# A normalizing last pass with its stages set further apart and one buffer per chunk

### Which function is being tuned?

```python
# 100000 nodes and 50000 edges, 64 features
agg = zeros.at[src].add(edge_attr); agg = agg.at[dst].add(edge_attr)
x = layernorm(x + relu(concat([x, agg]) @ W1 + b1) @ W2 + b2)
# attention over the edges, four heads: msg of each edge from x[dst], added up at node src
x = layernorm(x + segment_sum(msg, src))       # the last pass does this line's sum over two tensors and the layernorm

def layernorm(x):
    m = mean(x, axis=-1, keepdims=True); v = var(x, axis=-1, keepdims=True)
    return (x - m) / sqrt(v + 1e-5)
```

### What was edited?

The last pass has eight buffers (rows_l) that hold a chunk from its load to its store: it is summed, reduced by its mean and scaled in place, and the next load into the buffer waits for the store of the chunk eight before. The squares go to PSUM, and the small per-row results have four slots in place of two. In one step GpSimd adds f and scales f - 4, VectorE subtracts the mean of f - 1, sums the squares of f - 2 and inverts f - 3, and ScalarE stores f - 5, squares f - 1 and takes the root of f - 2. The operations themselves, their shapes and the bytes moved stay. Here is the diff, with "..." between its parts.

```diff
...
     SPARE = G * P
     JF, CH = J * F, SB // 2
-    assert SB % 4 == 1 and HELD % 8 == 0 and SHARED % 4 == 0
+    assert SB % 4 == 1 and HELD % 16 == 0 and SHARED % 4 == 0
 
 
...
         return 4 * i + off, off % 2
 
+    def at_last(i, off):
+        return 8 * i + off, off % 8
+
     def exists(k, last=SB):
         return not isinstance(k, int) or 0 <= k <= last
...
 
 
-        acc_in, x1_in = views(node_rows, 4, JL * F), views(edge_rows, 4, JL * F)
-        sq_last = [node_rows[:, (4 + s) * JL * F:(5 + s) * JL * F] for s in range(2)]
-        y_last = views(node_out, 4, JL * F)
-        total_l = slots_of(sb, "total_l", [P, JL])
-        sqsum_l = slots_of(sb, "sqsum_l", [P, JL])
-        std_l = slots_of(sb, "std_l", [P, JL])
+        rows_l = views(node_rows, 6, JL * F) + views(node_out, 2, JL * F)
+        x1_in = views(edge_rows, 4, JL * F)
+        total_l = slots_of(sb, "total_l", [P, JL], slots=4)
+        sqsum_l = slots_of(sb, "sqsum_l", [P, JL], slots=4)
+        std_l = slots_of(sb, "std_l", [P, JL], slots=4)
         rstd_l = slots_of(sb, "rstd_l", [P, JL], slots=4)
 
...
         node_in = slots_of(sem, "node_in", slots=4)
         x1_stored = slots_of(sem, "x1_stored", slots=4)
-        f_in = slots_of(sem, "f_in", slots=4)
-        f_stored = slots_of(sem, "f_stored", slots=4)
+        f_in = slots_of(sem, "f_in", slots=8)
+        f_stored = slots_of(sem, "f_stored", slots=8)
 
         chain = [{n: sem(f"{n}_{c}") for n in
...
 
             def load_last(i, off, kept=False):
-                f, s = at(i, off)
+                f, s = at_last(i, off)
                 n, c = last_size(f)
-                reuse(sp, S["f_out"], f - 3)
-                sp.dma_start(acc_in[off % 4][0:n, 0:c * F], last_nodes(acc, f)).then_inc(f_in[off % 4], 16)
+                reuse(sp, f_stored[s], 16 * (i + off // 8))
+                sp.dma_start(rows_l[s][0:n, 0:c * F], last_nodes(acc, f)).then_inc(f_in[s], 16)
                 if not kept:
                     reuse(sp, S["f_add"], f - 3)
-                    sp.dma_start(x1_in[off % 4][0:n, 0:c * F], last_nodes(x1, f)).then_inc(f_in[off % 4], 16)
+                    sp.dma_start(x1_in[off % 4][0:n, 0:c * F], last_nodes(x1, f)).then_inc(f_in[s], 16)
 
             for n in range(8):
                 load_last(0, n, kept=True)
-            with sp.Fori(2, HELD // 8) as i:
-                for n in range(4):
+            with sp.Fori(1, HELD // 16) as i:
+                for n in range(8):
                     load_last(i, n, kept=True)
-            with sp.Fori(HELD // 8, CH // 4) as i:
-                for n in range(4):
+            with sp.Fori(HELD // 16, CH // 8) as i:
+                for n in range(8):
                     load_last(i, n)
-            for f in range(CH // 4 * 4, CH + 2):
+            for f in range(CH, CH + 2):
                 load_last(0, f)
 
-            for s in range(4):
-                sp.wait_ge(f_stored[s], 16 * ((CH + 1 - s) // 4 + 1))
+            for s in range(8):
+                sp.wait_ge(f_stored[s], 16 * ((CH + 1 - s) // 8 + 1))
 
 
...
 
             def add_last(i, off, kept=False):
-                f, s = at(i, off)
+                f, s = at_last(i, off)
+                if not exists(f, CH + 1):
+                    return
                 n, c = last_size(f)
-                before = HELD // 8
-                m = i + off // 4 + 1
-                pool.wait_ge(f_in[off % 4], 16 * m if kept else 16 * before + 32 * (m - before))
-                if kept:
-                    other = held[0:n, bass.ds(f * JL * F, JL * F)]
-                else:
-                    other = x1_in[off % 4][0:n, 0:c * F]
-                nc.gpsimd.tensor_tensor(acc_in[off % 4][0:n, 0:c * F], acc_in[off % 4][0:n, 0:c * F], other,
+                before = HELD // 16
+                m = i + off // 8 + 1
+                pool.wait_ge(f_in[s], 16 * m if kept else 16 * before + 32 * (m - before))
+                other = held[0:n, bass.ds(f * JL * F, JL * F)] if kept else x1_in[off % 4][0:n, 0:c * F]
+                nc.gpsimd.tensor_tensor(rows_l[s][0:n, 0:c * F], rows_l[s][0:n, 0:c * F], other,
                                         ALU.add).then_inc(S["f_add"], 1)
 
             def scale_last(i, off):
-                f, s = at(i, off)
+                f, s = at_last(i, off)
                 if not exists(f, CH + 1):
                     return
                 n, c = last_size(f)
+                t = v3(rows_l[s][0:n, 0:c * F])
                 pool.wait_ge(S["f_rstd"], f + 1)
-                reuse(pool, f_stored[off % 4], 16 * (i + off // 4))
-                nc.gpsimd.tensor_tensor(v3(y_last[off % 4][0:n, 0:c * F]), v3(acc_in[off % 4][0:n, 0:c * F]),
-                                        rstd_l[off % 4][0:n, 0:c].unsqueeze(2).to_broadcast([n, c, F]),
+                nc.gpsimd.tensor_tensor(t, t, rstd_l[off % 4][0:n, 0:c].unsqueeze(2).to_broadcast([n, c, F]),
                                         ALU.mult).then_inc(S["f_out"], 1)
 
+            def last_step(i, off, kept=False):
+                add_last(i, off, kept)
+                scale_last(i, off - 4)
+
             pool.wait_ge(S["n_x1"], SB + 1)
             for n in range(8):
-                add_last(0, n, kept=True)
-                scale_last(0, n - 2)
-            with pool.Fori(2, HELD // 8) as i:
-                for n in range(4):
-                    add_last(i, n, kept=True)
-                    scale_last(i, n - 2)
-            with pool.Fori(HELD // 8, CH // 4) as i:
-                for n in range(4):
-                    add_last(i, n)
-                    scale_last(i, n - 2)
-            for f in range(CH // 4 * 4, CH + 4):
-                if f <= CH + 1:
-                    add_last(0, f)
-                scale_last(0, f - 2)
+                last_step(0, n, kept=True)
+            with pool.Fori(1, HELD // 16) as i:
+                for n in range(8):
+                    last_step(i, n, kept=True)
+            with pool.Fori(HELD // 16, CH // 8) as i:
+                for n in range(8):
+                    last_step(i, n)
+            for f in range(CH, CH + 6):
+                last_step(0, f)
 
 
...
 
             def square_last(i, off):
-                f, s = at(i, off)
+                f, s = at_last(i, off)
                 if not exists(f, CH + 1):
                     return
                 n, c = last_size(f)
                 act.wait_ge(S["f_dev"], f + 1)
-                reuse(act, S["f_sqsum"], f - 1)
-                nc.scalar.activation(sq_last[s][0:n, 0:c * F], acc_in[off % 4][0:n, 0:c * F],
+                reuse(act, S["f_sqsum"], f - 3)
+                nc.scalar.activation(pairs[off % 4][0:n, 0:c * F], rows_l[s][0:n, 0:c * F],
                                      ACT.Square).then_inc(S["f_sq"], 1)
 
             def root_last(i, off):
-                f, s = at(i, off)
+                f = at_last(i, off)[0]
                 if not exists(f, CH + 1):
                     return
                 n, c = last_size(f)
                 act.wait_ge(S["f_sqsum"], f + 1)
-                reuse(act, S["f_rstd"], f - 1)
-                nc.scalar.activation(std_l[s][0:n, 0:c], sqsum_l[s][0:n, 0:c], ACT.Sqrt, scale=1.0 / F,
+                reuse(act, S["f_rstd"], f - 3)
+                nc.scalar.activation(std_l[off % 4][0:n, 0:c], sqsum_l[off % 4][0:n, 0:c], ACT.Sqrt, scale=1.0 / F,
                                      bias=eps[0:n, 0:1]).then_inc(S["f_std"], 1)
 
             def store_last(i, off):
-                f, s = at(i, off)
+                f, s = at_last(i, off)
                 if not exists(f, CH + 1):
                     return
                 n, c = last_size(f)
                 act.wait_ge(S["f_out"], f + 1)
-                act.dma_start(last_nodes(out, f), y_last[off % 4][0:n, 0:c * F]).then_inc(f_stored[off % 4], 16)
+                act.dma_start(last_nodes(out, f), rows_l[s][0:n, 0:c * F]).then_inc(f_stored[s], 16)
 
             def last_step(i, off):
-                square_last(i, off)
-                root_last(i, off - 1)
-                store_last(i, off - 3)
+                store_last(i, off - 5)
+                square_last(i, off - 1)
+                root_last(i, off - 2)
 
             for n in range(8):
                 last_step(0, n)
-            with act.Fori(2, CH // 4) as i:
-                for n in range(4):
+            with act.Fori(1, CH // 8) as i:
+                for n in range(8):
                     last_step(i, n)
-            for f in range(CH // 4 * 4, CH + 5):
+            for f in range(CH, CH + 7):
                 last_step(0, f)
 
...
 
             def deviate_last(i, off):
-                f, s = at(i, off)
+                f, s = at_last(i, off)
                 if not exists(f, CH + 1):
                     return
                 n, c = last_size(f)
-                t = v3(acc_in[off % 4][0:n, 0:c * F])
+                t = v3(rows_l[s][0:n, 0:c * F])
```

(49 more changed lines are left out.)

### Where does the old version spend its time?

The page is one execution under the profiler, slowest core; times in us unless marked ns, Lnnn a source line. Parts: engine busy times, 40 slices in busy tenths (PEclk is TensorE's granted clock), DMA queues, the critical chain, the costliest instruction groups (busy, mean ns, idle before and its releaser), DMA issues. The chain is left out here.

```text
span 3415.2 us, 48920 instructions
## 1 busy us (share of the span) xinstructions
PE 1582.8 (46%) x14858; PEld 1254.1 (37%) x14858; DVE 1764.8 (52%) x5119; ACT 752.0 (22%) x1866; POOL 2497.4 (73%) x1673
## 2 busy tenths in 40 slices
PE   1122333333333333333088888888787878700000
PEld 0122333333333333333066666666665656600000
DVE  1233544444444444444077667676767677734444
ACT  0000000000000000000054444444444444411111
POOL 0255688888888888888768888888888888754545
PEclk9555555555555555555599898899888889855555
DMA  9988865565555555565445445565556555434554
GB/s 208 199 159 159 191 114 100 89 114 97 106 100 98 105 100 108 95 113 80 84 114 129 120 123 124 136 151 144 145 138 150 139 148 141 106 94 152 192 195 175
DMA packets 607214, 446.95 MB, mean 131 GB/s; under 512 B 494722, under 2 KB 514402, under 8 KB 607178
## 3 DMA queue, kind: packets, MB, share of 16 engines
q1 hardware_dynamic: 411304, 343.85, 34.0%
q0 software_dynamic: 187664, 76.94, 22.5%
q10 hardware_dynamic: 8210, 25.75, 1.8%
HBM read 229.34 MB, written 217.04 MB: 131 GB/s over the span
## 5 line engine op out<-in xcount | busy, mean ns | idle before, releaser
L436 POOL DMA_INDIRECT table<-pays,targets x391 | 629.5, 1610 | 300.9 <-DMA table<-zeros 127.4
L436 POOL DMA_INDIRECT acc<-pays,targets x391 | 649.0, 1660 | 137.7 <-issue 121.7
L436 POOL DMA_INDIRECT table<-payd,targetd x391 | 607.9, 1555 | 146.1 <-issue 117.7
L473 POOL DMA_INDIRECT edge_rows<-table,gidx x391 | 402.6, 1030 | 133.9 <-issue 109.2
L749 PE MATMUL pair<-parts,sames 128*128 128x64 bf16 x5856 | 273.5, 217 | 357.4 <-issue 238.9
L749 PEld LDWEIGHTS pair<-parts,sames 128*128 128x128 bf16 x5856 | 248.6, 113 | 405.3 <-issue 393.7
L749 PE MATMUL pair<-parts,samed 128*128 128x64 bf16 x2928 | 171.7, 240 | 433.5 <-DVE samed L931 433.5
L804 PE MATMUL pair<-xaT,w 128*128 128x512 f32 x588 | 364.8, 706 | 0.0
L815 PE MATMUL pair<-w,hT 128*128 128x64 f32 x2350 | 340.5, 295 | 0.0
L815 PEld LDWEIGHTS pair<-w,hT 128*128 128x128 f32 x2350 | 335.5, 220 | 1.8 <-issue 0.5
L749 PEld LDWEIGHTS pair<-parts,samed 128*128 128x128 bf16 x2928 | 156.4, 130 | 448.7 <-DVE samed L931 448.7
(11 more groups left out here) (102 smaller groups left out, 3087.5 us busy)
## 6 DMA issues: line engine op xcount, KB each, us to landing
node_rows<-table SPq DMA_DIRECT2D x97, 768.0 KB
same_kept<-sames SPq DMA_DIRECT2D x97, 320.0 KB, 3.9
sames<-same_kept SPq DMA_DIRECT2D x97, 320.0 KB, 3.2
table<-zeros SPq DMA_DIRECT2D x2, 12672.0 KB, 61.7
table<-zeros SPq DMA_DIRECT2D x24, 1056.0 KB
acc<-zeros SPq DMA_DIRECT2D x22, 1152.0 KB, 6.3
node_out<-in_x SPq DMA_DIRECT2D x97, 256.0 KB
table<-node_out SPq DMA_DIRECT2D x97, 256.0 KB, 3.7
```

Of the source, the lines that this page charges most:

```text
L436: nc.gpsimd.indirect_dma_start(dest[:, :], bass.IndirectOffsetOnAxis(ap=target[c][off % 4][:, g:g + 1], axis=0), pay[c][off % 4][:, g * F: ...
L473: nc.gpsimd.indirect_dma_start(xg[off % 4][0:n, g * ROW:(g + 1) * ROW], None, table[:, :], bass.IndirectOffsetOnAxis(ap=gidx[off % 4][0:n, ...
```

### How long did it take before?

| | before |
|---|---|
| median of 3 runs | 3421.33 us (3419.84 to 3424.44) |
| the profiled execution | 3416.92 us, its span 3415.2 us |
| busy over the span: PE, VectorE, ScalarE, GpSimd | 46%, 52%, 22%, 73% |
| last pass, first add to the end of the span | 3015.40 to 3415.2 us |

### What was expected?

GpSimd's two operations plus the subtraction's exclusion were to bound the last pass at 5.1 us a chunk, DMA near its limit. 48 x 3.06 = 147 us saved, less 11 for DMA and drain, gave 3285 us, range 3264 to 3322.

### What happened to the run time?

Faster: a run takes 4.0% less time than it did.

The kernel takes 3283.53 us (median of 4 runs, 3272.91 to 3291.73) against 3421.06 us before (4 runs), a ratio of 0.9595 (95% interval 0.9563 to 0.9626). It is faster, by 137.5 us, and lies 1.5 us from the forecast of 3285 us. The profiled execution took 3272.91 us, its span 3271.2 us.

A forecast was written before the change was run, and what follows sets the result against it.

The forecast's parts named there:

- The period: Last pass: a chunk should cost 1.90 + 2.34 - 0.04 + 0.92 = 5.1 us of GpSimd, against 8.16 before.
- The 0.92 us: Last pass: time per chunk in which VectorE's two-SBUF-input subtraction of the mean and GpSimd's add exclude each other.
- the sum: Last pass: 48 x 3.06 = 147 us saved, less 11 for DMA and a deeper drain, 136: 3285 us.
- The term that was mis-sized: Last pass: 11 us off for DMA and drain, with 0.2 to 0.3 us on each of 32 two-input chunks.
- The saving per chunk: Last pass: 3.06 us saved on each of 48 chunks, 147 us in all.
- The rival: Last pass: every VectorE operation excludes GpSimd, period 4.2 + 3.9 us, two more drain steps, 3432 us; slower given 0.02.

### Why was the prediction right, and where a term of it was off?

The forecast was 3285 us; 3283.53 us were measured, against 3421.06 before. The runs of the changed kernel lie 19 us apart (3272.91 to 3291.73), so the last few microseconds of that agreement are luck.

**The main cause.** Before, GpSimd's program scaled chunk f - 2 between the add of f and the add of f + 1. The scaling needs the inversion that VectorE reaches only after it has reduced chunk f, so the two engines took turns: 4.2 us of GpSimd and 3.9 us of VectorE, one after the other, a period (the time from one chunk's scaling to the next) of 8.08 to 8.16 us. The change scales f - 4, whose inversion is done a step earlier. Its period is 5.14 us, and the last pass takes 262.3 us in place of 399.8. With the new buffers and PSUM squares but the old distances the pass took 398.2 us and the kernel 3419.07 us (one run; before on that chip 3416.19); with the new buffers, only GpSimd's distance new and the store early in ScalarE's step, the pass took 261.8 us. The order of GpSimd's program is the main cause, shown from both sides.

**The buffers are its condition.** With the four old buffers and the scaling one chunk later, the kernel took 3457.12 us (one run), 41 us slower than before on that chip: each load then waits for a scaling that stands just ahead of the add that needs it, and GpSimd waited 5.1 us for loads in each chunk that loads two inputs. The store's place counts for the same reason: with GpSimd's distance alone new, the pass took 261.8 us with the store first in ScalarE's step and 288.3 us with the store behind the next square and root, where it started a median of 8.3 us after the scaling in place of 2.4. The squares in PSUM were not undone by themselves at the new distance, and no run scaled f - 3 with eight buffers, so whether all four chunks of distance are needed stays open. The reduction of the squares takes 1.21 us from SBUF before and from PSUM after, so they do not show as a gain of time; they free the two SBUF buffers that held squares.

**The period.** The forecast put it at 1.90 + 2.34 us of GpSimd, less 0.04, and 0.92 us in which the subtraction of the mean shuts GpSimd out, 5.1 us in sum; 5.14 us were measured. The 0.92 us was read from the first three adds of the pass before, which ran beside VectorE and took 7.94 us from the first start to the last end, in place of 7.02. That hides two overlaps of 0.04 us: the third add by itself took 3.34 us, 1.00 more than alone. After the change the add takes 0.99 us more and two overlaps take off 0.09, where the sum had 0.92 and 0.04, so these two slips cancel. What the period holds beside GpSimd's own work is the add's wait for the subtraction, which itself waits for the scaling to end. VectorE does not set the period, for in the run with its old distances and the early store it was busy for only 40.3 of 50 us at the same 5.14 us. That the exclusion hangs on the subtraction's two SBUF inputs was shown by moving the smaller one to PSUM: the subtraction went from 2.70 us to 1.22, the add from 3.27 to 2.34, the period of the chunks with no wait on a load from 5.14 to 4.16 us, and the kernel to 3240.04 us (0.9483 of before, 0.9467 to 0.9499). The Trainium skill (SBUF — State Buffer, section on who interferes with whom) says that a VectorE instruction with two SBUF inputs contends with a GpSimd instruction that reads SBUF, and one with at most one SBUF input, outside the two-port modes, does not; the traces agree on both, with 2.70 and 1.22 us, and the reductions, at one input, kept 1.16 to 1.22 us beside GpSimd.

**The term that was mis-sized.** The sum took 11 us off for DMA and a deeper drain, of which DMA was 0.2 to 0.3 us on each of the 32 chunks with two loads, 6 to 10 us. That step was wrong: the share did rise to 0.88 (0.86 was forecast), but a high share is not yet a wait. In place of 6 to 10 us, GpSimd waited 1.6 us in all for x1 in the pass, and even this was not lost, as an add that started late was held up less by the subtraction; with x1's loads left out the pass took 262.1 us against 262.3. The miss was made good by two others that go the other way. The saving per chunk was 3.06 us in the sum; the pass before took 8.08 us in some chunks and 8.16 in others, so it is nearer 8.12 - 5.14 = 2.98 us, 4 us less over 48 chunks. And filling and draining cost more: outside 48 periods the pass holds 262.3 - 246.7 = 15.6 us, against 399.8 - 389.8 = 10.0 us before, so 5.6 us and not the 1 to 5 that the sum left for it. 48 x 2.98 - 5.6 = 137.4 us is what the pass gained; the forecast had 136. The total is close partly because errors of a few microseconds cancelled.

**The rival.** Had every VectorE operation shut GpSimd out, the period would have stayed at 4.2 + 3.9 us, and the forecast put the time then at 3432 us (with two whole further steps of 8.1 us it would be some 3435; the difference decides nothing). The reductions beside GpSimd's operations, 1.16 to 1.21 us in the trace after, and the period of 5.14 us rule it out.

### What carries over to other kernels?

When two engines each wait about as long as the other works, look at the order of their programs before their speed: put the use of a result at least one full step behind the step in which the other engine makes it, and give the chunk enough buffers that the load, issued when the store has landed, still has those steps to arrive. Before summing what then overlaps, look for a place in the old trace where the two engines already overlap, if only for three instructions; here it gave the new period to within 1% (5.1 against 5.14 us). Where a VectorE operation with two SBUF inputs runs beside GpSimd, try to put the small input in PSUM: here that was worth another 40 us of the pass.

### What did the runs show of the hardware that was not expected?

- A second input of only 16 values a partition, read as a broadcast, is enough for the exclusion: the subtraction was shut out, and shut GpSimd out, as long as those row sums lay in SBUF (2.70 us for it and 3.27 us for the add; 1.22 and 2.34 us with them in PSUM).
- Time in which an engine is shut out is shown as busy. VectorE did the same operations before and after, yet its busy time over the span rose from 1764.8 to 1830.6 us, and in the pass it read 99%; no longer shut out, with the row sums in PSUM, it read 82% at a mean period of 4.5 us.
- The period did not depend on who waited for whom. In the change the subtraction shows 2.73 us and waits through most of the scaling; with VectorE at its old distance it comes later and shows 1.65 us, and VectorE waits 0.94 us a chunk for GpSimd; the add behind it shows 3.3 us and the period is 5.14 us in both.
- A high share of DMA cost little: with the row sums in PSUM it carried 347 GB/s at a share of 0.96, in 512 KB transfers both ways, with 11 us of waits in the pass. A store's median time to landing had already gone from 2.6 us at a share of 0.54 before to 5.6 and 7.3 us (by the buffer stored from) at 0.88.
